# Mirrors inside the first projection, and maxima spread by one product of ones with four diagonals

### What does this kernel compute?

```python
def layer(h, params):
    wl, b_l, ws, b_s, wr, b_r, g, beta = params
    u = jnp.einsum('bid,bjd->bij', h, h) / temper
    a = jax.nn.softmax(u, axis=-1)
    delta = a * adjacency_matrix
    attn = delta / (jnp.sum(delta, axis=-1, keepdims=True) + 1e-10)
    hl = h @ wl.T + b_l
    hs = h @ ws.T + b_s
    hr = h @ wr.T + b_r
    diag_a = jnp.diagonal(attn, axis1=1, axis2=2)
    ctx = einsum('bij,bjd->bid', attn * upper, hl) + diag_a[..., None] * hs \
        + einsum('bij,bjd->bid', attn * lower, hr)
    o = (ctx - mean) / jnp.sqrt(var + LN_EPS) * g + beta
    return (jax.nn.relu(o), None)
```

### What does the change do?

The first projection unit is split: the products of its first block of the contraction are issued, then the mirrors (in the order of tiles 2, 1, 3), then the rest. In layer 2 the maxima are written as fp32r; GpSimd multiplies each tile's column of maxima with the identity into a diagonal, and one product of a matrix of ones with the four diagonals spreads them, behind the second unit instead of the third. VectorE takes all four maxima ahead of the first eviction from the rotating banks, in the order of tiles 0, 2, 1, 3, and all three evictions beside the scores come first. The copy of the spread maxima signals in two parts; ScalarE's and VectorE's order in layer 2 and GpSimd's order of low parts and triangles are changed; a scratch tile goes, since the maxima and row sums write their discarded results to `et_lo` and `et_hi`. The units of a stage were already in this order in all four stages; a switch for another order is removed.

```diff
-    M_BEHIND = [JOINED.index((1, 3)) + 1 if MERGED[s] else 4 for s in range(STEPS)]
+    M_BEHIND = 2
-    MIRROR_ORDER = (1, 2, 3)
+    MIRROR_ORDER = (2, 1, 3)
+    ROW_ORDER = (0, 2, 1, 3)
-        neg_max = sb("neg_max", [P, TILES])
+        neg_max = sb("neg_max", [P, TILES], F32R)
+        max_diag = sb("max_diag", [P, TILES, P], F32R)
+        ones_r = sb("ones_r", [P, P], F32R)
...
# TensorE
                 def spread_max():
-                    pe.wait_ge(max_done, at(it, s, TILES, N_E))
+                    pe.wait_ge(max_on_diag, at(it, s, TILES, N_E))
                     wait_bank("M")
-                    for t in range(TILES):
-                        done = pe.transpose(bank(it, s, "M")[:, t * P:(t + 1) * P],
-                                            neg_max[:, t:t + 1].to_broadcast([P, P]), ident[:, :])
-                    done.then_inc(m_ready, 1)
+                    pe.matmul(bank(it, s, "M")[:, :], ones_r[:, :],
+                              max_diag[:, :, :].rearrange("p t c -> p (t c)"),
+                              start=True, stop=True).then_inc(m_ready, 1)
...
-                project(0, 0)
+                project(0, 0, range(0, 1))
                 for t in MIRROR_ORDER:
                     mirror(t)
-                project(0, 1)
-                for what in ORDERS[s][2:]:
+                project(0, 0, range(1, KB))
+                for what in ORDERS[s][1:]:
...
# ScalarE, layer 2
                 def copy_max():
                     act.wait_ge(m_ready, at(it, s, 1, N_M))
-                    act.activation(m_rows, bank(it, s, "M")[:, :], ACT.Copy)
+                    act.activation(m_rows, bank(it, s, "M")[:, :], ACT.Copy).then_inc(m_copied, 1)
                     act.activation(m_again, bank(it, s, "M")[:, 2 * P:3 * P], ACT.Copy).then_inc(m_copied, 1)
...
-                    for t in range(TILES):
+                    for t in ROW_ORDER:
                         row_sum(t)
+                    copy_max()
                     round_first(0)
-                    round_first(1)
-                    copy_max()
                     exp(0)
                     exp(1)
+                    round_first(1)
+                    exp(2)
+                    exp(3)
+                    round_e(0)
                     round_proj(1)
-                    exp(2)
-                    round_e(0)
-                    exp(3)
                     round_e(1)
...
# VectorE, layer 1
-                    evacuate_beside(1)
-                    evacuate_beside(2)
+                    for t in range(1, TILES):
+                        evacuate_beside(t)
                     mask(0)
-                    evacuate_beside(3)
...
# VectorE, layer 2
-                    row_max(0)
                     for t in range(1, TILES):
                         evacuate_beside(t)
+                    for t in ROW_ORDER:
+                        row_max(t)
                     evacuate(0, 0)
-                    for t in range(1, TILES):
-                        row_max(t)
                     evacuate(0, 1)
-                    evacuate(1, 3)
                     shift_scores(0)
                     shift_scores(1)
                     shift_scores(2)
+                    evacuate(1, 3)
                     shift_scores(3)
-                    evacuate(2, 3)
                     mask(0)
                     mask(1)
+                    evacuate(2, 3)
                     mask(2)
+                    mask(3)
                     evacuate(3, 3)
-                    mask(3)
                     e_low(0)
                     e_low(1)
                     evacuate(3, 4)
                     e_low(2)
+                    e_low(3)
                     evacuate(0, 2)
-                    e_low(3)
...
# GpSimd
+                def max_to_diagonal(t):
+                    pool.wait_ge(max_done, at(it, s, ROW_ORDER.index(t) + 1, N_E))
+                    pool.tensor_scalar(max_diag[:, t, :], ident[:, :], neg_max[:, t:t + 1].bitcast(F32), None,
+                                       ALU.mult).then_inc(max_on_diag, 1)
...
                 set_ones()
+                if s >= 2:
+                    for t in ROW_ORDER:
+                        max_to_diagonal(t)
                 first_low(0)
...
# GpSimd, layer 2
                     first_low(1)
                     proj_low(1)
                     proj_low(2)
+                    triangles(0)
                     proj_low(3)
-                    triangles(0)
                     triangles(1)
```

More of the change, by code:

```diff
@@ L42, in build_digcn @@
     OPS = layers * W_COLS + 2 * n_rows
-    MERGED = (True,True,True,True)
     UNIT_BLOCKS = {(t, k): slice(KB * k, KB * (k + 1)) for t in range(TILES) for k in range(3)}
@@ L54, in build_digcn @@
                         (1, 4): slice(6, 9), (2, 4): slice(6, 9), (3, 4): slice(4, 9, 2)})
-    PLAIN = [(t, k) for t in range(TILES) for k in range(2)] + [(t, 2) for t in range(TILES)]
-    JOINED = [(0, 0), (0, 1), (1, 3), (2, 3), (3, 3), (3, 4), (0, 2), (1, 4), (2, 4)]
-    P_ORDER = [JOINED if MERGED[s] else PLAIN for s in range(STEPS)]
-    M_BEHIND = [JOINED.index((1, 3)) + 1 if MERGED[s] else 4 for s in range(STEPS)]
+    UNITS = [(0, 0), (0, 1), (1, 3), (2, 3), (3, 3), (3, 4), (0, 2), (1, 4), (2, 4)]
+    M_BEHIND = 2
     TURN = [("T", db) for db in range(KB)]
     def order_of(s):
-        units = [("P", *p) for p in P_ORDER[s]]
+        units = [("P", *p) for p in UNITS]
         if s // 2 == 1:
-            units.insert(M_BEHIND[s], ("M",))
+            units.insert(M_BEHIND, ("M",))
         return units + (TURN if s in (1, 2) else [])
@@ L93, in build_digcn @@
     ONE = (1, 1, 1, 1)
-    N_P = tuple(len(P_ORDER[s]) for s in range(STEPS))
-    N_X = tuple(3 if MERGED[s] else 0 for s in range(STEPS))
+    NINE = (9, 9, 9, 9)
     N_E = (0, 0, 4, 4)
     N_M = (0, 0, 1, 1)
+    N_MC = (0, 0, 2, 2)
     N_Z = (4, 4, 0, 0)
@@ L121, in build_digcn @@
         dg = sb("dg", [P, 2, 2, 2, P], F32R)
-        e_sb = sb("e_sb", [P, TILES, n_rows])
         adj_sb = [sb(f"adj_{g}", [P, TILES, n_rows]) for g in "ab"]
@@ L198, in build_digcn @@
         row_sum_done = sem("row_sum_done")
+        max_on_diag = sem("max_on_diag")
         m_ready = sem("m_ready")
@@ L258, in bank, with p_count @@
             return rot_ps[place(it, s, unit) % ROT]
[L260 to L265, removed]
+        def p_count(t, k):
+            return UNITS.index((t, k)) + 1
         def all_pairs(body):
@@ L290, in build_digcn @@
         chunks = [(layer, kb) for layer in range(layers) for kb in range(KB)]
-        w_stages = [flat(e_sb, 0, 3 * dim), flat(z, 0, 3 * dim)] + [flat(x_sb, 0, 3 * dim)] * (1 + KB)
+        w_stages = [proj[:, TILES - 1, 0:3 * dim], flat(z, 0, 3 * dim)] + [flat(x_sb, 0, 3 * dim)] * (1 + KB)
         block = ctx.enter_context(nc.Block())
@@ L398, in _ @@
                 pe.matmul(rot_ps[0][:, :], diag_junk[:, 0, :], flat(diag_junk, 0, n_rows), start=True, stop=True)
-            pe.wait_ge(consts, 8)
+            pe.wait_ge(consts, 9)
             pe.wait_ge(x_norm_dve_done, TILES - X_ACT)
@@ L419, in wait_bank @@
                     if before[0] == "P":
-                        pe.wait_ge(p_freed, at(turn, r, p_count(r, *before[1:]), N_P))
+                        pe.wait_ge(p_freed, at(turn, r, p_count(*before[1:]), NINE))
                     elif before[0] == "T":
@@ L423, in wait_bank @@
                     else:
-                        pe.wait_ge(m_copied, at(turn, r, 1, N_M))
+                        pe.wait_ge(m_copied, at(turn, r, 2, N_MC))
                 def scored(t, kb, first_kb, last_kb):
@@ L443, in scores @@
                     pe.wait_ge(c_freed, at(it, s, t + 1, FOUR) - TILES)
-                    if not MERGED[s] or t == 0:
+                    if t == 0:
                         for kb in range(KB):
@@ L464, in beside, with project @@
                               for kb in range(KB)]).then_inc(beside_ready, 1)
-                def project(t, k):
-                    wait_bank("P", t, k)
+                def project(t, k, kbs=range(KB)):
+                    if kbs[0] == 0:
+                        wait_bank("P", t, k)
                     lo, hi = t * P, (t + 1) * P
@@ L470, in project @@
                     count = len(range(W_BLOCKS)[which])
[L471 to L474, removed]
+                    done = products(blocks(bank(it, s, "P", t, k)[:, 0:count * P], slice(0, count)),
+                                    [(a_t[0][:, kb, lo:hi], a_t[1][:, kb, lo:hi],
+                                      blocks(w_hi[layer][:, kb, :], which), blocks(w_lo[layer][:, kb, :], which))
+                                     for kb in kbs], first=kbs[0] == 0, last=kbs[-1] == KB - 1)
+                    if kbs[-1] == KB - 1:
+                        done.then_inc(p_ready, 1)
                 def mirror(t):
                     pe.wait_ge(off_copied, at(it, s, MIRROR_NEEDS[t], N_OFF))
-                    if MERGED[s]:
```

(48 more changed lines are left out.)

### What did one profiled run look like?

The page is one execution under the profiler, slowest core; times in us unless marked ns, Lnnn a source line. Parts: engine busy times, 40 slices in busy tenths (PEclk is TensorE's granted clock), DMA queues, the critical chain, the costliest instruction groups (busy, mean ns, idle before and its releaser), DMA issues.

```text
span 1185.8 us, 16968 instructions
## 1 busy us (share of the span) xinstructions
PE 1164.8 (98%) x6161; PEld 1069.2 (90%) x6161; DVE 872.2 (74%) x2064; ACT 484.7 (41%) x985; POOL 550.1 (46%) x573
## 2 busy tenths in 40 slices
PE   8999999999999999999999999999999999999997
PEld 6999989998999989999899999999989999899996
DVE  6767876678775877758777587775977668775677
ACT  4346423364343543435334343334433444335432
POOL 4574263543534445345444345443454433643236
PEclk9999999999999999999999999999999999999999
DMA  7421312013121131211212112221212203110010
GB/s 258 144 65 54 114 55 81 21 52 116 54 81 36 38 114 54 81 36 63 90 54 80 36 69 83 66 69 36 92 61 80 65 26 115 38 54 1 1 54 27
DMA packets 43475, 80.46 MB, mean 68 GB/s; under 512 B 6912, under 2 KB 24832, under 8 KB 43392
## 3 DMA queue, kind: packets, MB, share of 16 engines
q1 hardware_dynamic: 43104, 78.98, 20.1%
q10 hardware_dynamic: 288, 0.39, 0.1%
HBM read 66.72 MB, written 12.64 MB: 67 GB/s over the span
## 4 chain that ended last, share of the span: by engine, by line
PE 80%; DVE 11%; POOL 3%; ACT 3%; issue 3%; DMA 0%; POOLq 0%; DVEq 0%
PE u_ps L391 16%; PE u_ps L393 16%; PE u_ps L392 16%; PE rot_ps L393 9%; PE rot_ps L392 9%; PE rot_ps L391 9%; POOL hw_lo L1098 2%; DVE proj L832 2%; DVE u_ps L807 2%; DVE u_ps L787 2%; PE u_ps L481 2%; DVE et_lo L792 2%; PE rot_ps L488 1%; POOL dg L1110 1%; DVE u_ps L804 1%
## 5 line engine op out<-in xcount | busy, mean ns | idle before, releaser
L391 PE MATMUL rot_ps<-op_hi 128*128 128x384 f32 (+1 forms) x864 | 309.8, 359 | 0.0
L393 PE MATMUL rot_ps<-op_hi,op_lo 128*128 128x384 f32 (+1 forms) x864 | 306.8, 355 | 0.0
L392 PE MATMUL rot_ps<-op_lo,op_hi 128*128 128x384 f32 (+1 forms) x864 | 305.6, 354 | 0.0
L832 DVE TENSOR_TENSOR proj<-rot_ps,bias 128x384 f32<-128x384 f32 (+1 forms) x288 | 170.9, 598 | 111.1 <-PE rot_ps L393 110.2
L1098 POOL TENSOR_TENSOR hw_lo<-proj,hw_hi 128x768 fp32r<-128x768 f32 x96 | 158.3, 1649 | 120.7 <-ACT hw_hi L623 120.7
L588 ACT ACTIVATE u_off<-u_ps 128x128 f32<-128x128 f32 (+1 forms) x128 | 42.2, 331 | 420.5 <-PE u_ps L393 420.5
L1093 POOL TENSOR_TENSOR hw_lo<-proj,hw_hi 128x384 fp32r<-128x384 f32 x64 | 64.5, 1019 | 257.1 <-ACT hw_hi L616 257.1
L392 PEld LDWEIGHTS rot_ps<-op_lo,op_hi 128*128 128x128 f32 x864 | 162.4, 188 | 12.7
L391 PEld LDWEIGHTS rot_ps<-op_hi 128*128 128x128 f32 x864 | 162.4, 188 | 12.4
L393 PEld LDWEIGHTS rot_ps<-op_hi,op_lo 128*128 128x128 f32 x864 | 162.1, 188 | 11.7
L391 PE MATMUL u_ps<-op_hi 128*128 128x512 f32 (+1 forms) x393 | 151.9, 387 | 1.7 <-DVE op_lo L747 0.7
(11 more groups left out here) (92 smaller groups left out, 2108.6 us busy)
## 6 DMA issues: line engine op xcount, KB each, us to landing
x<-x_dram SPq DMA_DIRECT2D x16, 768.0 KB, 4.6
out_dram<-z SPq DMA_DIRECT2D x64, 192.0 KB, 1.9
x_norm<-x_dram SPq DMA_DIRECT2D x15, 768.0 KB, 4.4
xt_sb<-x_t_dram SPq DMA_DIRECT2D x15, 768.0 KB, 4.6
adj_a<-adj_t_dram SPq DMA_DIRECT2D x8, 1024.0 KB, 5.2
adj_b<-adj_t_dram SPq DMA_DIRECT2D x8, 1024.0 KB, 5.1
x_norm<-rows_dram SPq DMA_DIRECT2D x15, 512.0 KB, 3.7
x<-w_t_dram SPq DMA_DIRECT2D x4, 576.0 KB, 6.2
```

Of the source, the lines that this page charges most:

```text
L391: pe.matmul(dst, a_hi, b_hi, start=first and m == 0, stop=False)
L392: pe.matmul(dst[:, 0:b_lo.shape[1]], a_hi, b_lo, start=False, stop=False)
L393: done = pe.matmul(dst, a_lo, b_hi, start=False, stop=last and m == n - 1)
L832: dve.tensor_tensor(blocks(proj[:, t, 0:W_COLS], which), blocks(bank(it, s, "P", t, k)[:, 0:count * P], slice(0, count)), blocks(bias[:, l ...
```

### How fast was the old version?

| | before |
|---|---|
| median of three runs | 1187.7 us (1187.64 to 1188.02) |
| profiled execution, its own time | 1187.51 us |
| its span in the profile | 1185.8 us |
| TensorE busy, granted clock | 1164.8 us (98%), 0.998 |
| VectorE busy | 872.2 us (74%) |
| ScalarE busy | 484.7 us (41%) |
| GpSimd busy | 550.1 us (46%) |
| third eviction beside the scores (L821), in one stage | starts at 348.28 us, lasts 0.42 us; the first projection of that stage starts at 347.77 us |
| GpSimd on 128x4 elements (L1115) | 1104 ns mean |

### What was expected?

The prediction took TensorE, busy 98% of the span, to bound the kernel. It summed 1187.7 - 3.5 - 7.5 + 3.0 to about 1182.5 us and predicted 1182 us, range 1174 to 1191 us.

### What happened to the run time?

Faster: a run takes 0.91% less time than it did.

| | before | after |
|---|---|---|
| median | 1187.8 us (1187.64 to 1188.02) | 1177.1 us (1176.87 to 1177.26) |
| ratio, 95% interval | | 0.9909 (0.9894 to 0.9925) |
| profiled execution, its own time | 1187.51 us | 1176.87 us |
| its span in the profile | 1185.8 us | 1175.1 us |
| TensorE's share of the chain that ended last | 80% | 97% |

What follows compares the result with a forecast made beforehand.

Steps and rivals of the forecast that it cites:

- TensorE bounds, and only its stream and its waits count: Whole kernel: TensorE is busy 98% of the span, its waits on other engines total some 13 us; only these can change the time.
- The late waits vanish because the spread maxima come some 2 us earlier: Layer 2, behind the spread: TensorE's three late waits, 4.2, 2.5 and 2.0 us, should nearly vanish, -7.5 us.
- One product for four transposes: In 16 layer-2 stages, one product replaces four transposes, saving about 0.22 us each, -3.5 us; its wait allowed 0.1 us each, +1.5 us.
- The early mirrors cost a little: In 64 stages, as counted there, the last mirror wants the third eviction almost the moment it is done, +1.5 us.
- The first diagonal block no longer queues behind the last low part: On GpSimd behind the spread: the first diagonal block stops queueing behind the last low part; counted within the late waits' -7.5 us.
- The strongest way to the other side: GpSimd's small write near 1.1 us, TensorE standing 0.9 us before 16 products, late waits staying: about 1199 us; slower by over 0.2%: 0.16.

### Why was the prediction right about the cause and short on the size?

The main cause is shown: the maxima are spread one projection unit earlier in the 16 layer-2 stages, everything behind them on VectorE, ScalarE and GpSimd comes earlier, and three waits of TensorE late in those stages disappear. With the product moved back by one unit, all else unchanged, the kernel took 1190.0 us instead of 1177.1, and two of the three waits were back. So the new orders of the other engines do not remove the waits by themselves: with them and the late place 12.4 us of late waits are listed, against 8.7 us before. Whether the early place would be enough with VectorE's old order is not shown, as that order was not undone by itself.

- **TensorE bounds, and only its stream and its waits count: right.** TensorE holds 97% of the chain that ended last, GpSimd's 34.6 us of added work cost nothing on that chain, and the stages' lengths, taken from TensorE's starts, account for 10.6 of the 10.7 us.
- **The late waits vanish because the spread maxima come some 2 us earlier, -7.5 us: right in mechanism, too small.** VectorE's first shift of the scores came 2.05 us earlier behind the first projection, and the waits were worth 14.4 us. This is the mis-sized term. The prediction added up the idle time that the profile lists, 8.7 us. A product of 384 columns lasts 0.34 us, but in the stream the next one starts 0.17 us later; idle time is counted only from the end of the one before, so each wait hides some 0.17 us, and the first products after it start 0.25 to 0.29 us apart instead of 0.17. In one stage 0.24 and 0.52 us were listed and 1.27 us lost. The Trainium skill, "TensorE: Matmul & The Clock Gate", section "Step-by-step: what each phase is for", says that the drain of a matmul overlaps the fill of the next one, so that a lone matmul costs its drain and a stream does not. The trace agrees, with 0.34 us for one product, whose end the profile models, against 0.17 us between starts.
- **One product for four transposes, -3.5 us, less 1.5 us for its wait: wrong.** Net it gave nothing. The saving of 0.2 us a stage is right where the product doesn't wait: moved one unit later it held TensorE's stream 0.23 us, and the transposes 0.45 us. At the early place it starts 0.17 us late and holds up what follows a little longer than the transposes do. Its place was reckoned 0.16 us too late: the 6.1 us put down from a stage's first projection to the transposes take one start from the chain of waits (427.56 us) and the other from the timeline (421.49 us), in which the transposes start at 427.40 us, 5.9 us behind. GpSimd's write of one diagonal took 0.61 us, not the estimated 0.4 us, and the last one is what the product's weight load waits for (5.5 us in 16 stages). With the transposes put back at the early place the kernel took 1175.8 us, 1.3 us less than with the product.
- **The early mirrors cost a little, +1.5 us: too small, with a wrong count.** The prediction spoke of 64 stages; there are 32. The loss was 0.11 to 0.13 us in each layer-1 stage. In layer 2 the stretch that holds the mirrors, from the first product of the projections to the eleventh, grew by 0.13 us too (2.42 to 2.55 us), and with all mirrors put back it is 2.42 us again. Over 32 stages that is about 4 us. Moving the mirrors of the 16 layer-1 stages back gained 1.8 us. That the third eviction is what the last mirror waits for fits the kernel, in which the mirror asks for it, and the times in one stage (VectorE ended it at 382.56 us, the mirror's weight load followed at 382.67; ScalarE's last copy of scores was done at 382.10). But the profile names no releaser, and no run removed that eviction alone.
- **The first diagonal block no longer queues behind the last low part: true, but not a cause.** With that order and ScalarE's undone the kernel took 1177.8 us and no late wait came back.
- **The sum was added up wrongly.** 1187.7 - 3.5 - 7.5 + 3.0 is 1179.7, not 1182.5. By the terms as written the forecast would have been 2.6 us above the measurement. As the traces show them the terms are -14.4 for the waits, about +4 for the mirrors and +0.6 for the product against the transposes that it replaced (a layer-2 stage grew by 0.17 us up to and behind the spread, and 0.13 us of that are the mirrors). They come to -9.8; the last 0.9 us lie in the layer-2 stages between the spread and the late waits, some 0.05 us in each, and were not traced to a cause. That the forecast lies within 5 us is in part luck: the waits gave 7 us more than was put down for them, and the product and the mirrors together some 5 us less.
- **The strongest way to the other side did not come.** It was a time of about 1199 us, with GpSimd's small write near 1.1 us, a wait of 0.9 us before each product and the late waits staying; the write took 0.61 us and the waits went. With all mirrors put back behind the first projection TensorE did stand 0.7 us before each product, and the kernel took 1184.0 us.

### What carries over to other kernels?

Where one engine is the bound, price its waits by the distance between starts against the undisturbed stream, not by listed idle time: here 8.7 us listed were 14.4 us lost. When a long chain on other engines hangs on one small result, its place in the bound engine's order can be worth more than the cost of computing it: here 12.9 us for one place, against 1.3 us between the two ways to compute it. And a cheaper form that needs another engine's help can cost more than the plain one once it sits where there is no slack.

### What did the runs show of the hardware?

- GpSimd took 0.61 us (mean of 64) for a 128x128 product with a column of scalars, and 0.75 us (mean of 128, `dg<-et_hi,tri`) for a product of two tensors of 128x256 elements: half the elements took not half the time but four fifths.
- A TensorE stall of 0.17 us can be absent from the matmuls' waits and stand only among the weight loads', once under the name "issue" (5.3 us, 31 times) and once under GpSimd (5.5 us, 16 times).
- Four 128x128 fp32 transposes took as much of TensorE's stream as two fp32r products of 512 columns (0.45 against 0.23 us each on the chain of the kernel before).
